# Keys loaded in two halves, maxima turned by two transposes, ten buffers of exponentials

## What was changed

The load of a group's keys is cut into two halves of 512 tokens, each with three transfers; the first is ordered at slot 12.5 and the second at slot 20.5 of the unit. The minimum of the two columns of negated maxima (one for each half of the keys) is no longer taken by a VectorE operation before the transpose: both columns are transposed, by two TensorE operations into one bank, and the copy out of the bank becomes a reduction by minimum. PT has ten buffers and not eight, and a slot of ScalarE waits for the two readers of its buffer alone. `rel_raw` now lies in `g_skewed`. In the diff `PAIRED` is 1, so the order of the products with V stays.

```diff
-LAG = 2
+LAG, PAIRED = 2, 1
-PT_BUFS = 8
+PT_BUFS = 10
-K_AT, KIN_AT = (8, 16), 21
+K_AT, KIN_AT = (8, 16), (12.5, 20.5)
...
-                put(("nmc", w, pair), ve=at + n - 1)
                 put(("nm", w, pair), pe=at + n)
...
-            put(("kin", gi + 1), sp=at + KIN_AT)
+                put(("kin", gi + 1, half), sp=at + KIN_AT[half])
...
+        def summed(n):
+
+            u, at = divmod(n, SLOTS)
+            return u * SUMS + max(at - HG, at % HG) + 1
...
                     elif s[0] == "kin":
-                        gi = s[1]
-                        for h in range(HALVES):
-                            sp.wait_ge(k_out[h], (gi + 1) * 16)
+                        gi, half = s[1:]
+                        sp.wait_ge(k_out[half], (gi + 1) * 16)
+                        if gi >= 2:
                             sp.sem_inc(dma_carry, 1)
-                        if gi >= 2:
                             sp.wait_ge(s_full, (gi - 1) * HALVES * SLOTS)
...
-                        parts = k_rows[gi % 2].rearrange("(j d a n) -> a d j n", j=HG, a=2, n=TOK)
+                        cols = slice(half * HALF, half * HALF + HALF)
+                        parts = k_rows[gi % 2].rearrange("(j d a n) -> a d j n", j=HG, a=2, n=TOK)[:, :, :, cols]
                         for row in (0, 1):
-                            sp.dma_start(K[row:2 * D:2, gi % 2, :, A, :].bitcast(F32), parts[0]).then_inc(k_moved, 16)
-                        sp.dma_start(K[0:D, gi % 2, :, B, :].bitcast(F32), parts[1]).then_inc(k_moved, 16)
+                            sp.dma_start(K[row:2 * D:2, gi % 2, :, A, cols].bitcast(F32), parts[0]).then_inc(k_moved, 16)
+                        sp.dma_start(K[0:D, gi % 2, :, B, cols].bitcast(F32), parts[1]).then_inc(k_moved, 16)
...
-                    if j == 0:
-                        if m >= 2:
-                            act.wait_ge(pv_done, m - 1)
-                        if u and kt == 1:
-                            act.wait_ge(misc_full, done(("den", u - 1)))
-                    if kt >= 2:
-                        act.wait_ge(sum_done, u * SUMS + HG * max(kt - 3, 0) + j + 1)
-                    elif u and kt == 0:
-                        act.wait_ge(sum_done, (u - 1) * SUMS + HG * (SUMMED - 2) + j + 1)
+                    if n >= PT_BUFS:
+                        act.wait_ge(pv_done, (n - PT_BUFS) // HG + 1)
+                        act.wait_ge(sum_done, summed(n - PT_BUFS))
...
-                            nc.vector.tensor_copy(nmT[:, pair, :], ps[0:TILES // 2, 0:P]).then_inc(misc_free, 1)
+                            both = ps[0:TILES // 2, 0:2 * P].rearrange("p (a n) -> p n a", a=2)
+                            nc.vector.tensor_reduce(nm_row(pair), both, AX.X, ALU.min).then_inc(misc_free, 1)
...
-                    elif s[0] == "nmc":
-                        u, pair = s[1:]
-                        ve.wait_ge(mx_done, (2 * u + pair + 1) * TILES)
-                        of = slice(pair * TILES // 2, (pair + 1) * TILES // 2)
-                        nc.vector.tensor_tensor(nm_min[:, of], nm[:, 0, of], nm[:, 1, of], ALU.min).then_inc(nm_done, 1)
...
-                    pe.wait_ge(nm_done, 2 * u + pair + 1)
-                    nc.tensor.transpose(ps[0:TILES // 2, 0:P], nm_min[:, pair * TILES // 2:(pair + 1) * TILES // 2],
-                                        ident[:, :]).then_inc(misc_full, 1)
+                    pe.wait_ge(mx_done, (2 * u + pair + 1) * TILES)
+                    of = slice(pair * TILES // 2, (pair + 1) * TILES // 2)
+                    for half in range(2):
+                        last = nc.tensor.transpose(ps[0:TILES // 2, half * P:half * P + P], nm[:, half, of], ident[:, :])
+                    last.then_inc(misc_full, 1)
```

More of the change, by code:

```diff
@@ L110, in timetable @@
     put(("kout", 0, 1), sp=z + 16.5)
-    put(("kin", 0), sp=z + 16.7)
+    put(("kin", 0, 0), sp=z + 16.7)
+    put(("kin", 0, 1), sp=z + 16.8)
     for half in range(HALVES):
@@ L132, in timetable @@
     for pair, n in enumerate((48, 71)):
-        put(("nmc", 0, pair), ve=z + n - 1)
         put(("nm", 0, pair), pe=z + n)
@@ L144, in timetable @@
             put(("slot", n), pe=n, act=n)
-            done = n - LAG - (HG - 1)
-            if done >= 0 and done % HG == 0:
-                put(("pv", done // HG), pe=n)
+            group, left = divmod(n - LAG + 1, PAIRED * HG)
+            if group and left == 0:
+                for i in range(PAIRED):
+                    put(("pv", (group - 1) * PAIRED + i), pe=n)
             m, j = divmod(n, HG)
@@ L227, in timetable @@
     end = NU * SLOTS
-    put(("pv", NU * KT - 1), pe=end + 1)
+    for i in range(PAIRED):
+        put(("pv", NU * KT - PAIRED + i), pe=end + 1)
     put(("take", u), act=end + 2)
@@ L312, in attention @@
         on_lo = sb("on_lo", [P, HALF], F32R)
-        rel_raw = sb("rel_raw", [P, 2, REL + 1])
+        rel_raw = g_skewed[:, 0, 0:2, :, :].rearrange("p j a n -> p j (a n)")
         rel_g = sb("rel_g", [P, 2, 2, 2, REL + 1], F32R)
@@ L318, in attention @@
         nm = sb("nm", [P, 2, TILES])
-        nm_min = sb("nm_min", [P, TILES])
-        nmT = sb("nmT", [TILES // 2, 2, P], F32R)
+        nmT = sb("nmT", [D + TILES // 2, P], F32R)
+        nm_row = lambda pair: nmT[pair * D:pair * D + TILES // 2, :]
         stats = sb("stats", [P, 4, 6])
@@ L381, in attention @@
         mx_done = sem("mx_done")
-        nm_done = sem("nm_done")
         max_in = [sem(f"max_in{pair}") for pair in range(2)]
@@ L453, in run @@
                             sp.sem_inc(dma_carry, 1)
-                            sp.wait_ge(k_moved, (gi - 1) * 48)
+                            sp.wait_ge(k_moved, (gi - 1) * 96)
                         cols = slice(h * HALF, h * HALF + HALF)
@@ L656, in _ @@
                     n = s[1]
-                    m, j = divmod(n, HG)
-                    u, kt = divmod(m, KT)
                     act.wait_ge(s_full, n + 1)
-                    if j == 0:
-                        if m >= 2:
-                            act.wait_ge(pv_done, m - 1)
-                        if u and kt == 1:
-                            act.wait_ge(misc_full, done(("den", u - 1)))
-                    if kt >= 2:
-                        act.wait_ge(sum_done, u * SUMS + HG * max(kt - 3, 0) + j + 1)
-                    elif u and kt == 0:
-                        act.wait_ge(sum_done, (u - 1) * SUMS + HG * (SUMMED - 2) + j + 1)
+                    if n >= PT_BUFS:
+                        act.wait_ge(pv_done, (n - PT_BUFS) // HG + 1)
+                        act.wait_ge(sum_done, summed(n - PT_BUFS))
                     nc.scalar.activation(PT[:, n % PT_BUFS, :], st_ps[n % ST_BANKS][:, :], ACT.Exp).then_inc(exp_done, 1)
@@ L673, in _ @@
                     to = Q[MAX_ROW:MAX_ROW + 1, u % HALVES, B, 2 * pair:2 * pair + 2]
-                    act.dma_start(to.rearrange("a j (t n) -> a (j t) n", n=P).bitcast(F32), nmT[:, pair, :].bitcast(F32)).then_inc(max_in[pair], 16)
+                    act.dma_start(to.rearrange("a j (t n) -> a (j t) n", n=P).bitcast(F32), nm_row(pair).bitcast(F32)).then_inc(max_in[pair], 16)
                 elif s[0] == "norm":
@@ L784, in run @@
                         ve.wait_ge(mx_full, n + 1)
+                        if u and i % TILES == 0:
+                            ve.wait_ge(misc_full, done(("nm", u - 1, i // TILES)))
                         nc.vector.tensor_reduce(nm[:, i % 2, i // 2:i // 2 + 1], mx_ps[i % 2][:, :], AX.X, ALU.max,
                                                 negate=True).then_inc(mx_done, 1)
-                    elif s[0] == "nmc":
-                        u, pair = s[1:]
-                        ve.wait_ge(mx_done, (2 * u + pair + 1) * TILES)
-                        of = slice(pair * TILES // 2, (pair + 1) * TILES // 2)
-                        nc.vector.tensor_tensor(nm_min[:, of], nm[:, 0, of], nm[:, 1, of], ALU.min).then_inc(nm_done, 1)
                     elif s[0] == "rec":
@@ L898, in _ @@
                         if h == 0:
-                            pe.wait_ge(k_moved, (gi + 1) * 48)
+                            pe.wait_ge(k_moved, (gi + 1) * 96)
                     elif i == TILES:
```

## The computation

```python
x = x + attention(layernorm(x))
q, k, v = heads(x @ Wq + bq), heads(x @ Wk + bk), heads(x @ Wv + bv)   # 12 heads of 32, 1024 tokens
attn = einsum('bqd,bkd->bqk', q, k) / sqrt(32)
attn = attn + rel_bias_h[:, :, :, :, None] + rel_bias_w[:, :, :, None, :]
attn = softmax(attn, axis=-1)
x = x + (einsum('bqk,bkd->bqd', attn, v) @ Wp + bp)
t = layernorm(x)
x = x + shared_expert(t) + sum of the two best of three routed experts of t
```

## Where the time went without the edit

| | |
|---|---|
| time, median of 3 | 2413.08 us (2411.16 to 2415.14) |
| the profiled execution's own time | 2409.87 us |
| its span | 2408.1 us |
| busy: TensorE (PE), weight load (PEld), VectorE (DVE) | 2206.6, 1623.0, 1294.2 us |
| busy: ScalarE (ACT), GpSimd (POOL) | 1001.7, 1543.1 us |
| HBM read, written | 169.43, 89.84 MB |

### Its profile

One profiled execution on the slowest core, in us unless ns is written; L12 is line 12 of the kernel. 1 busy time (PEld: TensorE's weight loads), 2 busy tenths in 40 slices (PEclk: granted clock), 3 DMA queues, 4 the chain that ended last, 5 costly groups with the idle time before them and its releaser, 6 DMA issues. The chain is left out here.

```text
span 2408.1 us, 31235 instructions
## 1 busy us (share of the span) xinstructions
PE 2206.6 (92%) x11176; PEld 1623.0 (67%) x11176; DVE 1294.2 (54%) x2263; ACT 1001.7 (42%) x1617; POOL 1543.1 (64%) x1115
## 2 busy tenths in 40 slices
PE   4789899998999989999983899999899999999997
PEld 3456556565565655656541688888788888888886
DVE  5567767676777776777753454543233232333332
ACT  2255555554555555555541222223243333334341
POOL 4177677776778777788784431214876867676762
PEclk8699999999999999999996899999999999999999
DMA  6444542645426454264303222212454445454432
GB/s 217 96 103 106 131 112 75 160 105 128 106 75 168 107 125 112 77 169 112 77 7 140 64 58 53 53 40 100 138 138 138 121 136 138 130 146 127 142 86 27
DMA packets 249610, 261.53 MB, mean 109 GB/s; under 512 B 120688, under 2 KB 212592, under 8 KB 242160
## 3 DMA queue, kind: packets, MB, share of 16 engines
q1 hardware_dynamic: 223312, 167.16, 26.7%
q0 software_dynamic: 25376, 92.17, 13.5%
q10 hardware_dynamic: 768, 0.20, 0.0%
HBM read 169.43 MB, written 89.84 MB: 108 GB/s over the span
## 5 line engine op out<-in xcount | busy, mean ns | idle before, releaser
L598 POOL TENSOR_TENSOR psum_acc<-psum_acc,PT 128x512 f32<-128x512 f32 x576 | 731.2, 1301 | 60.6 <-ACT PT L669 58.7
L669 ACT ACTIVATE PT<-bank 128x512 f32<-128x512 f32 x768 | 453.4, 599 | 548.0 <-PE bank L928 531.3
L785 DVE TENSOR_REDUCE nm<-bank 128x1 f32<-128x512 f32 x768 | 518.9, 685 | 239.2 <-PE bank L906 235.2
L1475 DVE TENSOR_TENSOR bank<-bank,gated 128x512 f32<-128x512 f32 x156 | 109.1, 699 | 563.5 <-PE bank L1508 563.3
L1508 PE MATMUL bank<-hT_hi,ws_hi 128*128 128x512 f32 x936 | 369.5, 395 | 21.9 <-POOL ws_lo L1164 17.4
L1164 POOL TENSOR_TENSOR ws_lo<-raw,ws_hi 128x2304 fp32r<-128x2304 f32 x57 | 304.0, 5346 | 122.2 <-ACT ws_hi L1259 121.8
L906 PE MATMUL bank<-K,Q 128*128 128x512 f32 x768 | 335.7, 446 | 38.8 <-DMA Q<-q_rows 27.5
L1508 PE MATMUL bank<-hT_hi,ws_lo 128*128 128x512 f32 x936 | 370.2, 395 | 0.0
L1508 PE MATMUL bank<-hT_lo,ws_hi 128*128 128x512 f32 x936 | 369.8, 395 | 0.0
L927 PE MATMUL bank<-Q,K 128*128 128x512 f32 x768 | 319.7, 416 | 2.0 <-ACT PT L669 1.9
L906 PEld LDWEIGHTS bank<-K,Q 128*128 128x128 f32 x768 | 148.5, 194 | 235.1 <-DVE nm L785 157.3
(11 more groups left out here) (182 smaller groups left out, 3082.3 us busy)
## 6 DMA issues: line engine op xcount, KB each, us to landing
g_rows<-g_flat SPq DMA_DIRECT2D x192, 128.0 KB, 2.6
Q<-q_rows SPq DMA_DIRECT2D x72, 256.0 KB, 4.0
K<-k_rows SPq DMA_DIRECT2D x36, 512.0 KB, 7.8
k_rows<-staging SPq DMA_DIRECT2D x24, 512.0 KB, 3.2
q_rows<-staging SPq DMA_DIRECT2D x24, 512.0 KB, 3.1
g_skewed<-g_rows SPq DMA_DIRECT2D x192, 64.0 KB, 2.4
out<-ring SPq DMA_DIRECT2D x9, 768.0 KB, 3.5
w_hi<-w_split SPq DMA_DIRECT2D x33, 192.0 KB, 3.3
```

Source lines behind the costliest of these rows:

```text
L598: nc.gpsimd.tensor_tensor(psum_acc[:, j, :], slot(s[1] - 1) if kt == 1 else psum_acc[:, j, :], slot(s[1]), ALU.add).then_inc(sum_done, 1)
L669: nc.scalar.activation(PT[:, n % PT_BUFS, :], st_ps[n % ST_BANKS][:, :], ACT.Exp).then_inc(exp_done, 1)
L785: nc.vector.tensor_reduce(nm[:, i % 2, i // 2:i // 2 + 1], mx_ps[i % 2][:, :], AX.X, ALU.max, negate=True).then_inc(mx_done, 1)
L1475: nc.vector.tensor_tensor(u_ps[K % 2][:, :], u_ps[K % 2][:, :], gated[:, K % 2, :], ALU.mult).then_inc(hid_done, 1)
```

## Forecast, written ahead of the run

TensorE was taken to bound the attention stage, busy about nine tenths of it. 2413 - 20 (keys) - 10 (maxima) = 2383 us; with some turning into other waits, 2386 us was likeliest, range 2370 to 2404.

## Measured

The edit saved 2.4% of the run time.

The changed kernel takes 2353.12 us (median, 2352.02 to 2354.42), and the kernel before took 2412.12 us beside it: a ratio of 0.9759, with a 95% interval of 0.9738 to 0.9780. It is faster by 59 us, more than twice the 27 us of the forecast (2413 to 2386 us). The span of the profiled execution is 2350.9 us.

What follows compares the result with a forecast made beforehand.

Steps and rivals of the forecast that it cites:

- The two idle times of TensorE: In attention: the first maximum's wait for its queries (27.5 us, 11 events) and the maxima's transpose waiting for nm_min (21.0 us, 35).
- The keys' term: First maximum's wait for queries, 27.5 us in 11 events: half the keys moved earlier should give about 20 us back.
- the maxima's term: Transposes' wait for nm_min: without the VectorE minimum, 0.3 us saved in each of 35 events, about 10 us.
- That gains would shrink: Attention stage: some gain turns into other waits, as ScalarE's exponentials follow closely; 2386 us likeliest instead of 2383.
- The buffers were counted as nothing: Two more buffers of exponentials: worth nothing, because ScalarE waits for scores and hardly ever for a free buffer.
- The feared late gather of the bias products: Gather 3.9 us late beside early keys; bias transposes wait in 11 units, 43 us, giving about 2426 us; slower overall 0.09.

## Review

### Why the direction was right and the size was half of what came

**Which steps failed.** The forecast was 2386 us, a gain of 27 us: 20 us from the earlier keys and 10 us from the turn of the maxima, less 3 us that were to turn into other waits. The two idle times of TensorE that it named were the right ones; all three sizes were wrong. The keys' term came to 27.0 us of wait and some 7 us of clock, for which the forecast had put nothing; the maxima's term came to 22.1 us; and the two gains did not shrink but helped each other.

**The main cause.** The first half of a group's keys is loaded some nine slots earlier, so that half as many bytes lie ahead of the next unit's queries when their load is issued. With this alone the kernel took 2373.4 us where the kernel before took 2411.4 us; with the two halves ordered half a slot before the old place it took 2418.2 us. TensorE's wait for the queries was 27.5 us before, 0.5 us with the early half, 31.7 us with the late ones. In the kernel before, the 11 query loads with keys ahead of them needed 4.8 to 8.7 us from their issue to the first maximum, and those with no keys ahead 3.4 to 3.6 us; behind the second half alone, in the changed kernel, it was 3.4 to 3.9 us. The forecast had wanted the second half in before the query load starts. It was not: in each of the 11 units its last transfer landed 0.7 to 3.0 us after the issue of the queries, within the time that a query load takes by itself.

The Trainium skill's "DMA: Bandwidth & Descriptors" (Queues, rings and completion order) says that each DMA engine consumes the descriptors of one ring in order. The trace of the kernel before agrees: in each of the 11 units the first query transfer landed 0.9 to 1.6 us after the last of the keys ahead of it.

**The key load's price.** The forecast gave it 20 of the 27.5 us and no reason why the rest should stay; 0.5 us stayed. It also left out what a wait costs after it has ended. The windows of the kernel before around the longest of these waits, 5.1 us, in steps of 10 us and the middle one in halves (us, PE busy, granted clock, DMA share, GB/s):

```profile
540.00:550.00 10.00, 9.38 (x54) 1.00 0.88 182
550.00:560.00 10.00, 4.85 (x16) 0.74 0.83 199
560.00:570.00 10.00, 10.00 (x48) 0.92 0.01 2
...
550.00:555.00 5.00, 0.36 (x2) 0.98 1.06 204
555.00:560.00 5.00, 4.49 (x14) 0.50 0.60 195
```

TensorE sat idle for most of 5 us, and when it worked again, from 555 us, the granted clock was at its lower level: 0.50 is 1.2 GHz. The row from 560 us, at 0.92 and fully busy, still pays. In the kernel before, the clock fell in this way behind 5 of the 11 query waits, the longest five. The two levels are those of the Trainium skill's "TensorE: Matmul & The Clock Gate" (Part 1: The HAM clock gate), low after idling and high when busy. This trace shows both, 0.50 behind the idle time and 1.00 in the busy row ahead of it. Summed over windows of 10 us from 110 us up to the long wait for the small minimum in the last unit, the shortfall of the clock was 10.7 us before (to 1230 us) and 3.4 us with the keys halved alone (to 1200 us); behind that wait come 1.7 and 3.4 us. The changed kernel has no such wait, and its shortfall was 1.7 us up to 1210 us, where its stage ends.

So the early half took away 27.0 us of wait and 7.3 us of clock, and the stage began 1.8 us earlier (its first transpose of maxima at 87.5 and not 89.3 us). The last term is not clear of chance, as two runs that load the keys as before had it at 88.3 and 90.1 us. Together they make 36 us, where the medians differ by 38 us and the two profiled executions, from which the terms are read, by 32.4 us (spans of 2408.1 and 2375.7 us): the terms have the right size, but do not add up to the last few us.

**The maxima's price.** The forecast expected 0.4 us less in each of 35 waits, 0.1 us more for the second transpose, and so 10 us. The second transpose was priced right (0.38 us for two, 0.27 us for one). The saving was not: the wait fell from 25.2 to 3.1 us, by 22.1 us. The 35 events came from a stretch that ended at 1220 us and so missed the last and longest one, 4.2 us, and the typical 0.6 us wait vanished whole where 0.4 us were expected. The small minimum on VectorE had two operands in SBUF and ran beside GpSimd's sums, which also read SBUF. In 43 of its 48 cases a sum was running when it began, and each time it ended 22 to 27 ns after the end of a sum; in the other five it took 166 to 168 ns. Its longest case in the kernel before, by the timeline of VectorE, GpSimd and TensorE:

```profile
1232.13 4.20 DVE L791 TENSOR_TENSOR nm_min<-nm 128x8 f32<-128x8 f32 x1
```

```profile
1227.59 8.72 POOL L598 TENSOR_TENSOR psum_acc<-psum_acc,PT 128x512 f32<-128x512 f32 x7
```

```profile
1236.47 0.27 PE L911 MATMUL bank<-ident,nm_min 128*8 128x128 f32 x1 [4.19 <-DVE nm_min L791]
```

GpSimd's string of seven sums ended at 1236.31 us, the minimum at 1236.33 us, and TensorE had waited 4.19 us. Rewritten to read one operand, the same minimum took 170 ns in the median and 174 ns at most (612 and 4196 ns with two). The Trainium skill's "SBUF — State Buffer" (SBUF: two separate sides) calls the ports that VectorE and GpSimd share an exclusive lock, which a VectorE operation with two SBUF inputs also needs beside a GpSimd operation that reads SBUF. The runs agree: 612 ns in the median with two operands, 170 ns with one, beside the same sums.

**That gains would shrink.** The forecast cut its sum by 3 us, because ScalarE's exponentials follow closely. It was the other way round: the two gains help each other. Alone they gave 38 and 9 us, together 59 us. The turn of the maxima alone made TensorE arrive sooner at a query load that still had to land behind the keys: that wait grew from 27.5 to 34.8 us and the clock's shortfall from 10.7 to 19.1 us. With the keys halved the same turn was worth 20.7 us.

The account of the changed kernel closes. Between its first and its last transpose of maxima TensorE was busy for 1073.0 of 1147.2 us before, and for 1064.7 of 1089.0 us after: 49.9 us less idle time, nearly all of it the two waits (27.0 and 22.1 us), and 8.3 us less busy time in spite of 48 more transposes, which fits the 9.0 us by which the clock's shortfall fell. The first transpose came 2.2 us earlier, and what follows the last one took 3.2 us longer (1174.8 and 1171.6 us). That makes the 57.2 us by which the two spans differ; the medians differ by 59.0 us.

**What was right.** The buffers were counted as nothing: with eight, the keys in halves and the maxima turned, the kernel took 2352.7 us, with ten 2353.1 us. In the traces the last scores of the attention stage began at 1216.4 us with eight and at 1211.1 us with ten, but the spans were 2351.5 and 2350.9 us; why the 5 us did not last to the end was not tried. The reduction that replaces the copy is longer (408 ns in the median, the copy took 269 ns) and TensorE never waits for it; ScalarE does twice, 2.0 us in sum. The feared late gather of the bias products did not come: their writes took 3.9 us and not 2.6, and TensorE waited for bias products only once, at the start, for 11.9 us (16.5 us before).

### What to carry to other kernels

A long wait of TensorE costs its length and then the stretch at the lower clock behind it, so price it above its row in the trace, and count the whole stage. When two waits follow each other, remove the later one too: what the first gives back may only be spent at the second. And a tiny VectorE operation on the critical path should not read two operands from SBUF while GpSimd works; the minimum, median and maximum of its duration show such a stall at once.

### What the runs showed that was not expected

The 128x8 minimum took from 166 to 4196 ns with two operands. Usually it ended with the GpSimd sum that was running (1.3 us each), but the longest outlasted four sums that ran back to back, so the wait does not always end with the sum that was running. The same long case came in the two other kernels that keep the operation with two operands (4162 and 4160 ns). Why it lasts so long there was not tried.

Cutting the key load in halves and leaving both late made the kernel slower by 0.3%. The six transfers of 256 KB took 6.4 us in the median from issue to landing when late, and 5.2 us in the changed kernel. TensorE's wait for queries was 31.7 us and not 27.5, and the clock's shortfall up to 1230 us was 17.0 us and not 10.7; why the queries came later still was not tried.
